# Four-layer graph network: a four-unit ring for the kept edge rows, and attention products and additions in slices of three rows

**Profiler page.** How to read it: one execution, slowest core, us unless ns; L and a number is a source line. 1 busy time by engine, 2 the same in 40 slices (tenths; PEclk the granted TensorE clock), 3 DMA queues, 4 the chain that set the end, 5 groups by cost and what they waited for, 6 DMA issues and landing times. The chain is left out here.

```text
span 14912.4 us, 95989 instructions
## 1 busy us (share of the span) xinstructions
PE 3867.0 (26%) x15751; PEld 2525.5 (17%) x15850; DVE 7009.2 (47%) x10781; ACT 2521.3 (17%) x6154; POOL 8357.2 (56%) x7838
## 2 busy tenths in 40 slices
PE   2011122223211222326920000000421111127666
PEld 1011011222211122223420000000211111113322
DVE  8673355556444555552034555555532222234454
ACT  0411122233212223320000000000000000004454
POOL 0116777777577777770017777777157777750012
PEclk9997565666655665657955555555655555558788
DMA  0002544444336434454703633333126433344444
GB/s 2 12 27 57 69 84 90 96 96 102 68 73 83 90 90 96 101 91 165 259 26 91 96 98 98 98 98 99 16 79 91 111 105 105 104 105 159 146 171 148
DMA packets 840654, 1414.44 MB, mean 95 GB/s; under 512 B 191956, under 2 KB 623802, under 8 KB 827672
## 3 DMA queue, kind: packets, MB, share of 16 engines
q0 software_dynamic: 277856, 659.70, 22.2%
q10 hardware_dynamic: 448192, 336.76, 8.3%
q1 hardware_dynamic: 114552, 417.44, 8.1%
HBM read 1058.01 MB, written 355.29 MB: 95 GB/s over the span
## 5 line engine op out<-in xcount | busy, mean ns | idle before, releaser
L851 POOL DMA_INDIRECT ring<-gat_table,index x3640 | 4056.4, 1114 | 1172.0 <-issue 1041.1
L851 POOL DMA_INDIRECT ring<-kv_table,index x1820 | 2030.2, 1115 | 577.8 <-issue 524.3
L851 POOL DMA_INDIRECT ring<-b_table,index x1820 | 1730.9, 951 | 670.0 <-issue 516.8
L982 PE MATMUL pairs<-hot_lo,hot_hi 128*128 128x128 f32 x6272 | 949.9, 325 | 1234.2 <-ACT hot_lo L1012 1232.7
L1076 DVE TENSOR_TENSOR prod<-ring,p 128x1848 f32<-128x1848 f32 (+1 forms) x390 | 820.3, 2103 | 721.7 <-DVEq L107 682.0
L982 PEld LDWEIGHTS pairs<-hot_lo,hot_hi 128*128 128x128 f32 x6272 | 923.7, 238 | 1287.4 <-issue 1285.9
L1012 ACT ACTIVATE hot_lo<-hot_lo,wt 128x128 f32<-128x128 f32 x3136 | 934.3, 387 | 1167.5 <-remote 1009.8
L1642 DVE TENSOR_TENSOR tb<-bt,att 128x1792 f32 x130 | 263.2, 2024 | 1663.7 <-DVEq L107 1663.7
L976 PE MATMUL pairs<-nil 128*128 128x512 bf16 x686 | 341.4, 596 | 2675.6 <-ACT dstage L1021 2629.6
L1125 ACT ACTIVATE p<-x 128x84 f32<-128x84 f32 (+1 forms) x390 | 114.2, 293 | 5220.4 <-DVE x L1072 5220.4
L1664 PE MATMUL bt<-ident,ring 128*128 128x128 f32 x1820 | 417.3, 421 | 1932.1 <-PEq L107 1932.1
(11 more groups left out here) (372 smaller groups left out, 8955.0 us busy)
## 6 DMA issues: line engine op xcount, KB each, us to landing
dense_weights<-dstage ACTq DMA_DIRECT2D x196, 1024.0 KB
mat<-dense_weights SPq DMA_DIRECT2D x98, 1568.0 KB
kept<-tb ACTq DMA_DIRECT2D x132, 896.0 KB, 3.8
layer_out<-kept SPq DMA_DIRECT2D x130, 896.0 KB
at<-kept SPq DMA_DIRECT2D x130, 896.0 KB
ring<-gat_table,index POOLq DMA_INDIRECT x3640
ring<-kv_table,index POOLq DMA_INDIRECT x1820
ring<-b_table,index POOLq DMA_INDIRECT x1820
```

Source lines behind the costliest of these rows:

```text
L851: pool.indirect_dma_start(self.ring[:, r * UG + i, :], None, self.table, bass.IndirectOffsetOnAxis(self.index[:, half, at:at + 1], 0)).the ...
L982: mm = pe.matmul(self.ps[:, b, i * P:(i + 1) * P], self.hot_hi[:, 4 * b + i, :], self.hot_lo[:, 4 * b + i, :], start=False, stop=False, sk ...
```

**Old kernel.**

- time, median of 3: 14954.79 us (14942.3 to 14955.02)
- the profiled execution: 14914.23 us, span 14912.4 us
- PE / DVE / ACT / POOL busy: 26% / 47% / 17% / 56%
- mean granted TensorE clock: 0.643 of full speed
- the two kept passes together (first to last relu): 13355.1 to 14873.4 us
- gathers of the attention passes, layer 0 / layer 2: 3640 / 1820

**Task.**

```
# layer 0 (twice), the same shape of work in layer 2
alpha = softmax over the edges of a node of leaky_relu(alpha_s[src] + alpha_d[dst])
out   = segment_sum(h[src] * alpha, dst)
# layer 3
e   = (h[dst] - h[src]) @ theta_w.T + h[src] @ phi_w.T
e   = relu(bn0(e))            # statistics over all edges
e   = e @ fc1_w.T
e   = relu(bn1(e))            # statistics over all edges again
agg = segment_sum(e, dst) / count
```

**Patch.**

`KeptUnits` gets a tile of its own with four slots instead of two slots in the layer's output tile; loads of two units are issued ahead, and the loops run over rounds of four units with two units before them. In `edge_spread` the batch of own values comes before every four units instead of every two in the first seven rounds, and some scratch tiles move into the output tile, which is now free there. In `attention_pass` the product, the scaling and the two additions are issued in slices of three rows: 5, 3, 3 and 3 instructions in place of four.

```diff
@@ attention_pass, unit
-                dve.tensor_tensor(by_head(prod[:, :, :]), by_head(got[:, :, 0:VB]),
-                                  weight[:, 0:UG, :]..., ALU.mult).then_inc(ga.used, 1)
-                c(dve.tensor_tensor(by_head(acc[:, :, :]), by_head(acc[:, :, :]),
-                                    weight[:, UG:UG + B7, :]..., ALU.mult))
-                c(dve.tensor_tensor(prod[:, 0:B7, :], prod[:, 0:B7, :], prod[:, B7:UG, :], ALU.add))
-                dve.tensor_tensor(acc[:, :, :], acc[:, :, :], prod[:, 0:B7, :], ALU.add)
+                for at, n in split(UG, 3):
+                    part = slice(at, at + n)
+                    ins = dve.tensor_tensor(by_head(prod[:, part, :]), by_head(got[:, part, 0:VB]),
+                                            weight[:, part, :]..., ALU.mult)
+                ins.then_inc(ga.used, 1)
+                for at, n in split(B7, 3):
+                    part, own = slice(at, at + n), slice(UG + at, UG + at + n)
+                    scaled = c.go(dve.tensor_tensor(by_head(acc[:, part, :]), by_head(acc[:, part, :]),
+                                                    weight[:, own, :]..., ALU.mult))
+                c.until(scaled)
+                for at, n in split(B7, 3):
+                    part = slice(at, at + n)
+                    paired = c.go(dve.tensor_tensor(prod[:, part, :], prod[:, part, :],
+                                                    prod[:, B7 + at:B7 + at + n, :], ALU.add))
+                c.until(paired)
+                for at, n in split(B7, 3):
+                    part = slice(at, at + n)
+                    dve.tensor_tensor(acc[:, part, :], acc[:, part, :], prod[:, part, :], ALU.add)
@@ KeptUnits
-        self.k, self.kept, self.coef, self.slots = k, kept, coef, slots
+        self.slots = s.sb("kept_ring", [P, RU, S * W7])          # RU = 4
-        self.loaded = [k.sem(f"tb{h}_in") for h in range(2)]
+        self.loaded = [k.sem(f"tb{h}_in") for h in range(RU)]
-        eng.sem_inc(self.tb_free, 2)
+        eng.sem_inc(self.tb_free, RU)
...
-            with sp.Fori(0, self.pairs(sp)) as i:
-                for h in range(2):
-                    claim(sp, self.tb_free)
-                    ... load unit 2 * i + h into slot h
+            for r in range(2):
+                fetch(r, r)
+            with sp.Fori(0, self.rounds(sp)) as i:
+                for r in range(RU):
+                    fetch((r + 2) % RU, RU * i + r + 2)
@@ edge_spread, the same on ScalarE, TensorE and VectorE
-                with act.Fori(0, NB) as b:
-                    own_batch(b)
-                    source.act_unit(act, 0)
-                    source.act_unit(act, 1)
+                source.act_units(act, (0, 1))
+                with act.Fori(0, NB) as b:
+                    own_batch(b)
+                    source.act_units(act, (2, 3, 0, 1))
```

More of the change, by code:

```diff
@@ L1075, in unit @@
                 weight = p[:, :, :].rearrange("p s (w h) -> p (s w) h", h=heads)
-                dve.tensor_tensor(by_head(prod[:, :, :]), by_head(got[:, :, 0:VB]),
-                                  weight[:, 0:UG, :].unsqueeze(3).broadcast_to([P, UG, heads, dim + 1]),
-                                  ALU.mult).then_inc(ga.used, 1)
-                c(dve.tensor_tensor(by_head(acc[:, :, :]), by_head(acc[:, :, :]),
-                                    weight[:, UG:UG + B7, :].unsqueeze(3).broadcast_to([P, B7, heads, dim + 1]),
-                                    ALU.mult))
-                c(dve.tensor_tensor(prod[:, 0:B7, :], prod[:, 0:B7, :], prod[:, B7:UG, :], ALU.add))
-                dve.tensor_tensor(acc[:, :, :], acc[:, :, :], prod[:, 0:B7, :], ALU.add)
+                for at, n in split(UG, 3):
+                    part = slice(at, at + n)
+                    ins = dve.tensor_tensor(by_head(prod[:, part, :]), by_head(got[:, part, 0:VB]),
+                                            weight[:, part, :].unsqueeze(3).broadcast_to([P, n, heads, dim + 1]),
+                                            ALU.mult)
+                ins.then_inc(ga.used, 1)
+                for at, n in split(B7, 3):
+                    part, own = slice(at, at + n), slice(UG + at, UG + at + n)
+                    scaled = c.go(dve.tensor_tensor(by_head(acc[:, part, :]), by_head(acc[:, part, :]),
+                                                    weight[:, own, :].unsqueeze(3).broadcast_to(
+                                                        [P, n, heads, dim + 1]), ALU.mult))
+                c.until(scaled)
[7 more added lines that the diff above has]
+                    dve.tensor_tensor(acc[:, part, :], acc[:, part, :], prod[:, part, :], ALU.add)
                 c.reset()
@@ L1754, with __init__ @@
 class KeptUnits:
-    def __init__(self, k, s, kept, coef, slots):
-        self.k, self.kept, self.coef, self.slots = k, kept, coef, slots
+    def __init__(self, k, s, kept, coef):
+        self.k, self.kept, self.coef = k, kept, coef
+        self.slots = s.sb("kept_ring", [P, RU, S * W7])
         self.r4 = s.sb("r4", [P, 2 * S, QW])
-        self.loaded = [k.sem(f"tb{h}_in") for h in range(2)]
+        self.loaded = [k.sem(f"tb{h}_in") for h in range(RU)]
         self.tb_free, self.r4_free, self.relued = k.sem("tb_free"), k.sem("r4_free"), k.sem("relued")
@@ L1765, in few, with rounds, fetch, act_units @@
         return eng.If(pairs_of_units(self.k, eng) <= CAP // 2)
-    def pairs(self, eng):
-        return pairs_of_units(self.k, eng, CAP // 2)
+    def rounds(self, eng):
+        return eng.value_load(self.k.total[0:1, 1:2], min_val=NB + 1, max_val=CAP // RU)
     def prime(self, eng):
-        eng.sem_inc(self.tb_free, 2)
+        eng.sem_inc(self.tb_free, RU)
         eng.sem_inc(self.r4_free, 2 * S)
     def sync(self, sp):
-        with self.few(sp):
-            with sp.Fori(0, self.pairs(sp)) as i:
-                for h in range(2):
-                    claim(sp, self.tb_free)
[L1779 to L1784, removed]
+        def fetch(r, unit):
+            claim(sp, self.tb_free)
+            u = unit if isinstance(unit, int) else unit.with_bounds(min_val=0, max_val=CAP - 1)
+            sp.dma_start(self.slots[:, r, :], self.kept[ds(u, 1), :, :].rearrange("g p c -> (g p) c")
+                         ).then_inc(self.loaded[r], 16)
+        with self.few(sp):
+            for r in range(2):
[3 more added lines that the diff above has]
+                    fetch((r + 2) % RU, RU * i + r + 2)
+    def act_units(self, act, slots):
+        for r in slots:
+            self.act_unit(act, r)
+    def act_unit(self, act, r):
+        claim(act, self.loaded[r], 16)
         for q in range(2 * S):
             claim(act, self.r4_free)
-            at = h * S * W7 + q * QW
-            act.activation(self.r4[:, q, :], self.slots[:, at:at + QW], ACT.Relu,
+            act.activation(self.r4[:, q, :], self.slots[:, r, q * QW:(q + 1) * QW], ACT.Relu,
                            bias=self.coef[:, 1:2], scale=self.coef[:, 0:1]).then_inc(self.relued, 1)
@@ L1797, in edge_spread @@
         s = k.sub(st)
-        source = KeptUnits(k, s, kept, coef, flat2(k.out[:, :, :]))
-        stats, fold = s.sb("stats", [P, CAP * 2 * S, 2, 3]), s.sb("fold", [P, CAP * 2 * S, 2])
-        own, prod = s.sb("own", [P, W7]), s.sb("prod", [P, W7])
+        source = KeptUnits(k, s, kept, coef)
+        stats = s.sb("stats", [P, CAP * 2 * S, 2, 3])
+        fold = flat2(source.slots[:, :, :])[:, 0:CAP * 4 * S].rearrange("p (g h) -> p g h", h=2)
+        own, prod = (flat2(k.out[:, i * B7:(i + 1) * B7, :]) for i in range(2))
         pad_sums = s.sb("pad_sums", [P, NB, 2])
@@ L1812, in own_batch @@
                 claim(act, own_free)
-                act.activation(own[:, :], at[:, ds(b * W7, W7)], ACT.Relu, bias=coef[:, 1:2],
+                act.activation(own, at[:, ds(b * W7, W7)], ACT.Relu, bias=coef[:, 1:2],
                                scale=coef[:, 0:1]).then_inc(own_ready, 1)
             with source.few(act):
-                last = source.pairs(act)
+                last = source.rounds(act)
+                source.act_units(act, (0, 1))
                 with act.Fori(0, NB) as b:
                     own_batch(b)
-                    source.act_unit(act, 0)
-                    source.act_unit(act, 1)
+                    source.act_units(act, (2, 3, 0, 1))
                 with act.Fori(NB, last):
-                    source.act_unit(act, 0)
-                    source.act_unit(act, 1)
+                    source.act_units(act, (2, 3, 0, 1))
         @block.tensor
@@ L1841, in _ @@
             with source.few(pe):
-                last = source.pairs(pe)
+                last = source.rounds(pe)
+                for u in range(2):
+                    unit()
                 with pe.Fori(0, NB):
                     own_batch()
-                    unit()
-                    unit()
+                    for u in range(RU):
+                        unit()
```

(36 more changed lines are left out.)

**Estimate beforehand.** GpSimd's gathers were taken to pace attention, and load and consumption of a slot in series the kept passes. From 14955 us, 380 us for attention and 370 us for the kept passes came off: 14205 us, range 13950 to 14480.

**Outcome.** New time over old: 0.9311, so faster.

| | before | after |
|---|---|---|
| time, median | 14948.55 us (4 runs) | 13913.93 us (4 runs, 13911.47 to 13915.35) |
| ratio | | 0.9311, 95% interval 0.9295 to 0.9327 |
| profiled span | 14912.4 us | 13909.7 us |
| gathers of the attention passes (busy and idle before), layer 0 / layer 2 | 5228 / 2608 us | 4820 / 2570 us |
| `edge_spread`, first to last product of a unit | 764 us | 452 us |

The kernel became 1035 us faster, 36 us beyond the lower end of the forecast range. The spans of the two traces differ by 1003 us. Here is where that went.

A forecast was written before the change was run, and what follows sets the result against it.

The forecast's parts named there:

- the kept passes: Passes `edge_spread` and `edge_mean`: four slots hide the load, 3.6 us a unit; gain reckoned at 470 us, taken as 370.
- own batches and band ends: In `edge_spread` and `edge_mean`: about 5 us per own batch and 8 us per band end, on top of 3.6 us a unit.
- stalls that would let the clock fall: In `edge_spread` and `edge_mean`: such stalls may remain, so 370 us was taken instead of a gain of 470 us.
- Attention in layer 0: Attention pass, layer 0: slices stretch gathers less, 1.3 of 2.4 us a unit back over 260 units, 340 us.
- gathers held by the weight building: Layer 0 attention: the weight building keeps its own hits, so only 1.3 of 2.4 us a unit comes back.
- Attention in layer 2: Attention pass, layer 2: score product stays whole, so perhaps 0.3 us a unit over 130 units, 40 us.
- The other side: Low TensorE clock throughout the kept passes, more gathers hit, no attention gain: 15020 us; chance of slower by over 0.2%: 0.02.

**Why the prediction was too cautious.**

The direction and both mechanisms were right, shorter VectorE operations that hold GpSimd's gathers less and a ring of slots that hides the loads. The gain was put at 750 us (380 in attention, 370 in the kept passes) and was 1035 us. The time fell 36 us below the range, whose lower end was 13950 us.

**What made the kernel faster.** Two things in separate stages. A third and fourth slot for the units of 896 KB that are read back hide their load: with this ring and attention as before the kernel took 14372 us against 14924, 552 us less. VectorE's long operations in the attention passes no longer hold GpSimd's gathers: with the slices and the two old slots it took 14479 us, 445 us less. The sum, 997 us, is the whole change but for the spread of the runs of before (14890 to 14955 us beside these kernels).

**The term that was mis-sized: the kept passes.** The step went in two parts, and both erred to the same side. First a unit was reckoned at 3.6 us plus own batches and band ends, 500 and 525 us for the two passes, a gain of 470 us. Measured were 452 and 486 us, 558 us less than before, 88 us more than the 470: in the steady stretch of `edge_spread` TensorE ran without a gap at its full clock, 2.99 us a unit. The trace of before held nearly this number. The first line here is one unit at the granted clock of 1.0; the second is two units, part of them at the low clock, behind a wait of 3.13 us:

```profile
13454.56 3.25 PE L1832 MATMUL e<-r,fc 128*128 128x448 f32 x8 [0.71 <-PEq L107]
...
13677.69 7.95 PE L1832 MATMUL e<-r,fc 128*128 128x448 f32 x16 [3.13 <-PEq L107]
```

So 3.6 us a unit left room that nothing called for. The extras hid part of the miss: 130 units at 2.99 us are 389 us, and the 63 and 97 us that are left of the two passes are more than the 35 and 56 us put on for own batches and band ends. Then 100 us were taken off for stalls that would let the clock fall, with no row behind them. They did not come: the clock rose from 0.80 and 0.86 to 0.96 and 0.94. The depth that was needed could have been worked out as well. Where TensorE ran at its full clock, two slots gave a unit each 4.7 us, so a slot was occupied for 9.4 us; over three slots that is an estimated 3.1 us, about TensorE's own 3.0. With three places the kernel took 13940 us, with four 13914, with two 14465. The low clock was a part, not the whole: with six small products in TensorE's waits and only two places the kernel was 143 us faster, at a clock of 0.97 instead of 0.82 in `edge_spread`, and the other 408 us to the four slots remained.

**Attention in layer 0, right in kind, somewhat low.** 340 us were expected; the gathers together took 408 us less (mean from 1114 to 985 ns, 3640 of them, and 63 us more of waits against it). What the hits cost after slicing was put at 0.5 us a unit, 0.1 us for each of four or five gathers, and that was right: 4.7 gathers a unit began beside the slices and lost 0.43 us together, 0.04 to 0.06 us beside the additions and scalings and about 0.2 us beside the products. Too high were the 0.6 us a unit that the sum left to gathers held by the weight building, the work for layer 1's dense rows that VectorE does beside. Before, the gathers beside its two comparisons lost 0.07 us a unit, after the change 0.11 us; 2.3 of the 2.4 us had come from two gathers a unit, one beside the product (1.36 us) and one beside the first addition (0.92 us). Slices of seven rows measured 283 us slower than three rows, as the length of the held operation demands.

**Attention in layer 2, right in the number, with luck in it.** 40 us were expected, from a guess of 0.3 us a unit, and 38 us came. The score product of 2.14 us stayed whole and held a gather in every unit, 1.5 us on average after the change where it had been 1.4. The gather beside the product lost 0.32 us instead of 0.89. But the whole scaling and additions had cost the gathers nothing there, because no gather began beside the scaling, and those beside the additions began together with them and were not held. Beside their slices the gathers lost 0.23 us a unit. The prediction did not have that balance. Cutting the score product in slices of three rows as well took another 189 us off, to 13725 us. The Trainium skill, SBUF — State Buffer, section Who interferes with whom, says that a VectorE instruction with two inputs in SBUF contends with a GpSimd instruction that reads SBUF, and that the one issued first keeps the port until it is done. The traces agree: gathers that began inside such operations were stretched to their end and 0.8 us beyond, those that began within 0.04 us of the operation's start took the normal 0.95 us, and beside the reduction behind the score product a gather took 0.95 us.

**The other side.** The low clock throughout the kept passes, with a time of 15020 us, did not come about; more depth raised the clock. That the slices would hit more gathers did come true, 4.7 a unit in layer 0 instead of two, but a hit cost 0.09 us on average instead of 1.1.

**What I had not seen.** That slices can be too short. At one row a slice, 132 elements, the kernel took 14454 us, 540 us more than at three: the records show gathers held through a whole run of back-to-back products and scalings to the next wait, up to 4.2 us. With a wait behind each one-row slice the gathers' mean fell from 1084 to 981 ns, but VectorE became what layer 0 waits for, and the time rose to 14596 us.

**What to carry to other kernels.**

Where an engine finishes its share in less time than a transfer's load and use take together, divide that sum by the busiest engine's time a unit: that is the number of slots (here 9.4 us by 3.0 us), and the gain is down to about that engine's time at its full clock, if the waits between its bursts had also cost it the clock, as they had here. Where GpSimd issues the gathers that set the pace, look for gathers longer than their median and for the VectorE operation they overlap, and cut every such operation: here the one left whole was worth 189 us. An operation beside which the gathers keep their normal time gains nothing by being cut: the additions of layer 2 cost the gathers more in slices than whole. Cut to about half a microsecond, not as fine as possible: measure one size on either side.

**What the runs showed of the hardware that was not expected.**

- A few hundredths of a microsecond decide whether a gather is held. Gathers that began 0.02 to 0.04 us behind a whole addition of layer 2 were not held, and the addition took 1.21 us where the scaling of its size took 1.14; those that began 0.05 to 0.07 us behind the first addition of layer 0 took 1.88 us.
- A gather waits not only for the one VectorE instruction. In the kernel with one-row slices 92 of 323 gathers beside the products were held over all the following one-row products and scalings, until VectorE reached a wait, 2.79 us in the lines shown and 4.18 us at most. With 396-element slices of 0.48 us a period it got in between. One-row additions, equally dense, held nobody longer than 1.27 us, and of 51 gathers that began beside the one-row scalings only one took over 1.3 us. What sets these apart was not tried.
- The transfers have little left: in the steady stretch of `edge_spread` the DMA engines were 88% busy at 305 GB/s. By an estimate from this the transfers of a unit need about 2.6 us (0.88 of 2.99), so a faster TensorE would soon meet them.
